# A fused adaLN block on one core: another order of work in the tail, between the last attention layer and the experts

### What is the reference?

```python
x = L0_attn_x                                        # 8 x 512 x 128, f32
h = _layernorm(x) * (1 + ca) + sa
x = x + ga * attention_layers(h)                     # 4 layers, ends in a layernorm
h = _layernorm(x) * (1 + cb) + sb
x = x + gb * ffn(h)

def ffn(x):
    logits = x_tokens @ router_w + router_b
    vals, idx = top_k(softmax(logits), 2)            # 2 of 16 experts
    pos = (cumsum(one_hot(idx)) * one_hot(idx)).sum(axis=1) - 1   # place in the expert
    expert_inputs = zeros((E, C, d)).at[idx_flat, pos_c].add(x_pair)
    expert_outputs = vmap(_mlp)(expert_inputs, w_gate, w_up, w_down)
    gathered = expert_outputs[idx_flat, pos_c] * (vals_flat * within)[:, None]
    return x + _mlp(x, sw_gate, sw_up, sw_down) + output_tokens    # shared expert: _mlp of all tokens
```

### What was edited?

GpSimd does the roots of rows 5 and 6 ahead of most left-over scatters, and its tail takes the roots among the scatters at other points. For rows 5 to 7, VectorE computes the shift (`dve_shift`) where GpSimd did, and row 7 is normalised by ScalarE like rows 5 and 6. Rows 3 and 4 are a routing group of their own, as before, and VectorE goes through it earlier than through row 5's second norm. The drain keeps two intermediate results in SBUF in the place of PSUM's bank 7. The shared expert of rows 0 to 4 is woven between the turns, logits and counts, from the end of the drain on.

```diff
@@ -267,7 +267,7 @@
         COUNTS_AT = (28, 0)
         LOOP_ROWS = 3
         LAST_BANKS = (0, 1, 4, 6)
-        F_BY_ACT, G_BY_ACT = (0, 1, 2, 3, 5, 6), (0, 1, 2, 5, 6)
+        F_BY_ACT, G_BY_ACT = (0, 1, 2, 3, 5, 6, 7), (0, 1, 2, 5, 6, 7)
         ROUTES = ((0, 3), (3, 5), (5, 7), (7, 8))
 
         def due(places, i, s):
@@ -562,12 +562,22 @@
 
         def centred(b):
 
-            return ps[:, 7 if b == B - 1 else 2, :].rearrange("p (n d) -> p n d", n=NT)
+            return ps[:, 7, :].rearrange("p (n d) -> p n d", n=NT)
+
+        def dve_shift(dve, b, name, mean_var, small):
+            dve.wait_ge(q[name + "_rstd"], b + 1)
+            dve.scalar_tensor_tensor(out=small[:, 3, :], in0=mean_var[:, :, 0], scalar=-1.0, in1=small[:, 2, :], op0=ALU.mult,
+                                     op1=ALU.mult).then_inc(q[name + "_shift"], 1)
+
+        def dve_f_shift(dve, b):
+            dve_shift(dve, b, "f", f_mean_var[:, b % 2], f_small[:, b % 2])
+
+        def dve_g_shift(dve, b):
+            dve_shift(dve, b, "g", g_mean_var[:, b % 2], g_small[:, b % 2])
 
         def dve_f_centre(dve, b):
             dve.wait_ge(q["f_mv"], (b + 1) * NT)
-            if b < B - 1:
-                dve.wait_ge(q["h_ready"], b)
+            dve.wait_ge(q["h_ready"], b)
             for n in range(NT):
                 ins = dve.scalar_tensor_tensor(out=centred(b)[:, n, :], in0=X[:, b * NT + n, :], scalar=f_mean_var[:, b % 2, n, 0:1],
                                                in1=mod[:, b, 2, :], op0=ALU.subtract, op1=ALU.mult)
@@ -612,14 +622,14 @@
             wait(pool, q["f_norm"], turns(F_BY_ACT, b - 2))
             wait(pool, q["x2_ready"], b - 1)
             pool_root(pool, b, "f", f_mean_var[:, b % 2], f_small[:, b % 2])
-            if b in F_BY_ACT:
+            if b in F_BY_ACT and b <= LOOP_ROWS:
                 pool_shift(pool, b, "f", f_mean_var[:, b % 2], f_small[:, b % 2], turns(F_BY_ACT, b))
 
         def pool_g_root(pool, b):
             wait(pool, q["g_norm"], turns(G_BY_ACT, b - 2))
             wait(pool, q["h_ready"], b - 1)
             pool_root(pool, b, "g", g_mean_var[:, b % 2], g_small[:, b % 2])
-            if b in G_BY_ACT:
+            if b in G_BY_ACT and b <= LOOP_ROWS:
                 pool_shift(pool, b, "g", g_mean_var[:, b % 2], g_small[:, b % 2], turns(G_BY_ACT, b))
 
         def shift_input(pool, k, s):
@@ -801,17 +811,19 @@
 
         def pool_tail(pool):
 
-            def scatter_row(first_one, last_one):
+            def scatters(first_one, last_one):
                 for n in range(first_one, last_one):
                     pool_scatter(pool, n // 2, n % 2)
 
             late = 2 * LOOP_ROWS * NT
+            scatters(late, late + 2)
+            pool_g_root(pool, 5)
+            scatters(late + 2, late + 4)
+            pool_g_root(pool, 6)
             pool_f_root(pool, 7)
-            scatter_row(late, late + 3)
-            pool_g_root(pool, 6)
-            scatter_row(late + 3, late + 5)
+            scatters(late + 4, late + 9)
             pool_g_root(pool, 7)
-            scatter_row(late + 5, 2 * TILES)
+            scatters(late + 9, 2 * TILES)
 
             for e in range(E):
                 par = e % 2
@@ -850,22 +862,28 @@
             pe.wait_ge(gelu_done, TILES * L)
             pe_turn(pe, 3, ps[:, 3, :])
             pe_logits(pe, 3)
+            pe.wait_ge(y2_done, TILES * L)
+            shared(0)
             pe_turn(pe, 4, ps[:, 3, :])
             pe_logits(pe, 4)
-            pe.wait_ge(y2_done, TILES * L)
+            shared(1)
             pe_counts(pe, 1)
+            shared_down(0)
+            shared(2)
+            shared_down(1)
             pe_turn(pe, 5, ps[:, 3, :])
             pe_logits(pe, 5)
             pe_turn(pe, 6, ps[:, 3, :])
             pe_logits(pe, 6)
-            shared(0)
+            shared(3)
+            shared_down(2)
             pe_counts(pe, 2)
             pe_turn(pe, 7, ps[:, 3, :])
             pe_logits(pe, 7)
-            shared(1)
-            shared_down(0)
+            shared(4)
             pe_counts(pe, 3)
-            for r in range(2, B):
+            shared_down(3)
+            for r in range(5, B):
                 shared(r)
                 shared_down(r - 1)
             shared_down(B - 1)
@@ -921,21 +939,29 @@
                 act.activation(hT_all[:, r * S:(r + 1) * S], ps[:, 4, :], ACT.Copy).then_inc(q["shd_sb"], 1)
 
             act_turned(act, 3, ps[:, 3, :])
+            shared_gates(0)
+            act_turned(act, 4, ps[:, 3, :])
             act_f_norm(act, 5)
-            act_turned(act, 4, ps[:, 3, :])
             act_route(act, 1)
+            act_f_norm(act, 6)
+            shared_gates(1)
+            shared_kept(0)
+            shared_gates(2)
             act_g_norm(act, 5)
-            act_f_norm(act, 6)
+            shared_kept(1)
             act_turned(act, 5, ps[:, 3, :])
             act_g_norm(act, 6)
+            act_f_norm(act, 7)
             act_turned(act, 6, ps[:, 3, :])
             act_route(act, 2)
-            shared_gates(0)
+            act_g_norm(act, 7)
+            shared_gates(3)
+            shared_kept(2)
             act_turned(act, 7, ps[:, 3, :])
-            shared_gates(1)
             act_route(act, 3)
-            shared_kept(0)
-            for r in range(2, B):
+            shared_gates(4)
+            shared_kept(3)
+            for r in range(5, B):
                 shared_gates(r)
                 shared_kept(r - 1)
             shared_kept(B - 1)
@@ -983,44 +1009,52 @@
                 dve.wait_ge(q["ua_ps"], r + 1)
                 dve.tensor_tensor(hid_a[:, :], sil_a[:, :], ps[:, 2, :], ALU.mult).then_inc(q["eha_done"], 1)
 
+            dve_f_shift(dve, 5)
+            dve_f_statistics(dve, 6)
             f_mult(dve, 5)
-            f_add(dve, 5)
-            dve_g_statistics(dve, 5)
-            dve_f_statistics(dve, 6)
             dve_logits_shift(dve, 3, 5)
+            dve_f_shift(dve, 6)
+            shared_hidden(0)
             dve_route_choose(dve, 1, 0)
-            dve_f_statistics(dve, 7)
             dve_route_choose(dve, 1, 1)
             dve_route_weights(dve, 1)
-            g_mult(dve, 5)
+            f_add(dve, 5)
             dve_route_pick(dve, 1)
             dve_route_place(dve, 1)
+            dve_g_statistics(dve, 5)
+            shared_hidden(1)
+            f_mult(dve, 6)
+            f_add(dve, 6)
+            dve_g_statistics(dve, 6)
+            dve_f_statistics(dve, 7)
+            dve_g_shift(dve, 5)
+            shared_hidden(2)
+            dve_g_shift(dve, 6)
+            dve_f_shift(dve, 7)
+            g_mult(dve, 5)
             g_add(dve, 5)
-            f_mult(dve, 6)
-            dve_f_centre(dve, 7)
-            f_add(dve, 6)
-            dve_f_finish(dve, 7)
-            dve_g_statistics(dve, 6)
+            g_mult(dve, 6)
+            g_add(dve, 6)
+            f_mult(dve, 7)
+            f_add(dve, 7)
             dve_g_statistics(dve, 7)
-            g_mult(dve, 6)
-            dve_g_centre(dve, 7)
-            g_add(dve, 6)
-            dve_g_finish(dve, 7)
             dve_logits_shift(dve, 5, 7)
+            dve_g_shift(dve, 7)
             dve_route_choose(dve, 2, 0)
             dve_route_choose(dve, 2, 1)
             dve_route_weights(dve, 2)
+            g_mult(dve, 7)
+            g_add(dve, 7)
             dve_route_pick(dve, 2)
             dve_route_place(dve, 2)
-            shared_hidden(0)
+            shared_hidden(3)
             dve_logits_shift(dve, 7, 8)
-            shared_hidden(1)
             dve_route_choose(dve, 3, 0)
             dve_route_choose(dve, 3, 1)
             dve_route_weights(dve, 3)
             dve_route_pick(dve, 3)
             dve_route_place(dve, 3)
-            for r in range(2, B):
+            for r in range(4, B):
                 shared_hidden(r)
 
             def shared_add(r):
@@ -1323,7 +1357,6 @@
                 wait(pool, xg1_done, tiles - 2)
                 pool.tensor_tensor(X[:, at:at + 2, :], xg1[:, :, :], gains[:, 1, layer:layer + 1, :].to_broadcast([P, 2, D]), ALU.add
                                    ).then_inc(x1_ready, 2)
-                scatter_next(2)
                 root2(last - 2, mv2, var2[:, :], rstd2[:, :])
                 shift_2(last - 2, mv2)
                 wait(pool, mv1_done, tiles)
@@ -1335,13 +1368,13 @@
                 root2(last - 1, last_mean_var, var2[:, :], rstd2[:, :])
                 shift_2(last - 1, last_mean_var)
                 pool_f_root(pool, 4)
+                scale_2(last - 1)
                 root2(last, z_mean_var, z_small[:, 0, :], z_small[:, 2, :])
                 pool_g_root(pool, 4)
-                scale_2(last - 1)
+                pool_f_root(pool, 5)
+                scatter_next(1)
+                pool_f_root(pool, 6)
                 scatter_next(2 * LOOP_ROWS * NT - scattered[0])
-                pool_f_root(pool, 5)
-                pool_g_root(pool, 5)
```

(5 more changed lines are left out.)

### What does the profiler show before the change?

How to read it: one execution, slowest core, us unless ns; L and a number is a source line. 1 busy time by engine, 2 the same in 40 slices (tenths; PEclk the granted TensorE clock), 3 DMA queues, 4 the chain that set the end, 5 groups by cost and what they waited for, 6 DMA issues and landing times. The chain is left out here.

```text
span 1095.1 us, 18589 instructions
## 1 busy us (share of the span) xinstructions
PE 928.4 (85%) x4818; PEld 662.2 (60%) x4818; DVE 833.0 (76%) x2380; ACT 565.1 (52%) x1416; POOL 767.1 (70%) x980
## 2 busy tenths in 40 slices
PE   1677999999999999999989999989979158899970
PEld 0344667666676766666666777666656135677750
DVE  3688888888888888889989888988868573266435
ACT  2335556666656666666667666646544223233320
POOL 3477877776776776777889867768886567157770
PEclk9989999999999999999999999999999558999995
DMA  9993000000000000000000000000000001144439
GB/s 239 271 222 36 1 1 1 2 1 1 1 1 2 1 1 1 1 1 1 1 1 1 1 2 1 1 6 11 12 10 13 12 30 54 40 123 143 138 96 237
DMA packets 67344, 47.15 MB, mean 43 GB/s; under 512 B 22386, under 2 KB 58658, under 8 KB 67114
## 3 DMA queue, kind: packets, MB, share of 16 engines
q1 hardware_dynamic: 52792, 32.77, 12.8%
q0 software_dynamic: 4608, 9.51, 2.6%
q10 hardware_dynamic: 9842, 3.69, 1.4%
HBM read 24.71 MB, written 21.23 MB: 42 GB/s over the span
## 5 line engine op out<-in xcount | busy, mean ns | idle before, releaser
L1210 POOL TENSOR_TENSOR kv<-qk,v 128x1024 f32<-128x1024 f32 x128 | 252.2, 1971 | 4.6 <-DVE qk L1775 4.3
L1382 PE MATMUL ps<-kv,tri 128*128 128x384 f32 (+1 forms) x768 | 247.2, 459 | 0.0
L1781 DVE TENSOR_TENSOR prod<-ps,qk 128x1152 f32<-128x1152 f32 x128 | 173.1, 1353 | 55.5 <-PE ps L1382 55.5
L1382 PEld LDWEIGHTS ps<-kv,tri 128*128 128x128 f32 x768 | 139.5, 195 | 70.3 <-issue 4.7
L1789 DVE TENSOR_REDUCE red<-prod 128x144 f32<-128x1152 f32 x128 | 173.2, 1353 | 4.4
L1431 PE MATMUL ps<-x1T,w 128*128 128x512 f32 x240 | 125.9, 606 | 4.0 <-ACT hT L1614 0.6
L1420 PEld LDWEIGHTS ps<-w,hT 128*128 128x128 f32 x960 | 113.9, 195 | 11.1 <-issue 11.1
L1420 PE MATMUL ps<-w,hT 128*128 128x128 f32 x960 | 118.8, 278 | 0.0
L821 POOL DMA_INDIRECT expert_out_scratch<-kv,dest_u x80 | 77.8, 973 | 54.5 <-DVE kv L1041 32.5
L1585 ACT ACTIVATE rl<-ps 128x256 f32<-128x256 f32 x128 | 48.6, 380 | 123.3 <-PE ps L1370 122.8
L1370 PE MATMUL ps<-wqkv,xT 128*128 128x384 f32 x256 | 108.3, 506 | 0.0
(11 more groups left out here) (265 smaller groups left out, 2133.9 us busy)
## 6 DMA issues: line engine op xcount, KB each, us to landing
kv<-expert_in_scratch SPq DMA_DIRECT2D x16, 330.0 KB, 3.0
expert_in_scratch<-room SPq DMA_DIRECT2D x16, 325.0 KB, 11.7
expert_out_scratch<-room SPq DMA_DIRECT2D x4, 1024.0 KB, 10.9
mod<-mod_scratch SPq DMA_DIRECT2D x1, 2304.0 KB, 9.1
x_wide<-in_L_attn_x_dram SPq DMA_DIRECT2D x8, 256.0 KB, 6.4
ewg<-in_L_ffn_w_gate_dram SPq DMA_DIRECT2D x16, 88.0 KB
expert_out_scratch<-kv,dest_u POOLq DMA_INDIRECT x80
w<-in_L_attn_W_dram SPq DMA_DIRECT2D x1, 1024.0 KB, 9.0
```

The costliest lines, as they stand in the source:

```text
L1210: pool.tensor_tensor(kv[:, n, 0:HD * D].rearrange("p (e h d) -> p e h d", e=HD, h=H), qk[:, n, 1, :].rearrange("p (h d) -> p h d", h=H).un ...
L1382: mm = pe.matmul(ps_cum[:, j, 0:columns], tri[:, :], kv[:, n, j * CB:j * CB + columns], start=True, stop=True)
L1781: dve.tensor_tensor(prod[:, :].rearrange("p (b e c) -> p b e c", b=3, e=3), ps_cum.rearrange("p b (e c) -> p b e c", e=3), qk[:, n, 0, :]. ...
```

### How fast was the old version?

| | |
|---|---|
| median of three runs | 1095.9 us |
| the profiled execution | 1096.96 us, span 1095.1 us |
| busy over the span: TensorE / VectorE / ScalarE / GpSimd | 85% / 76% / 52% / 70% |
| ScalarE's table loads (mean of one) | 1283 ns |
| scatter `expert_in_scratch<-x_wide,scat_u`, 64 of them: issue to landing | 2.3 us |
| load `kv<-expert_in_scratch`, 16 of them: issue to landing | 3.0 us |

### Faster or slower?

Run time went down by 1.8%.

The changed kernel took 1076.0 us (median of four runs, 1074.99 to 1078.6), the kernel before 1096.0 us (four runs, 1095.67 to 1096.72). The ratio is 0.9821, with a 95% interval of 0.9802 to 0.9839: faster by 1.8%. The profiled execution took 1075.55 us, with a span of 1073.7 us, 21.4 us less than before.

What follows compares the result with a forecast made beforehand. TensorE was taken to set the pace, then GpSimd's scatters: 923.3 us plus some 10 of waits, 2.4 landing and 3 load put the first transposes near 938.5, not 954.8, about 16 us sooner; forecast 1080.0 us, range 1072 to 1089.

Steps and rivals of the forecast that it cites:

- TensorE's idle stretch bounds the kernel, and the weaving fills it: TensorE, 9.08 of 38 us busy from 857 to 895, takes shared rows there, ending near 931, about 23 us earlier.
- The scatters become the limit: GpSimd, after row 5's root: 47 scatters, 59.4 us, and five roots, 6.5 us, end at 923.3 us at the earliest.
- Rows 5 to 7 are routed 4 to 6 us sooner: Routing in the tail: rows 5 to 7 come 4 to 6 us sooner, counting the extra vector work between them.
- The first transposes start near 938.5: Start of the experts on TensorE: scatters at 933, plus 2.4 us landing and 3 us load, instead of 954.8.
- Row 5's root: On GpSimd: starts at about 856 us, not 863.59 behind five scatters, and is through near 857.4.
- GpSimd's waits: Added to the scatters' end: some 10 us, for row 3 and 4's places, row 7's statistics and later routes.
- the landing: Between the scatters and the experts' load: 2.4 us for the last scatter to land.
- The expert phase just moves forward: From the first transposes on: the expert phase, itself untouched, moves forward by about 16 us.
- Three more table loads, mostly in slack: ScalarE takes three more table loads of 1.28 us each, mostly in slack.
- The way to the other side: Half-clock woven products delay turns and counts of rows 5 to 7; routes end some 20 us later: 1100 us; slower 0.05.

### Why was the prediction right, and where it was off?

It named 1080.0 us, from 1072 to 1089, with 92% for faster. The kernel took 1076.0 us, from 1096.0. The main cause of the measured outcome is that the shared expert's work went from behind the last row's routing into the stretch in which TensorE idled: without that part, and with all the rest of the change, the kernel took 1094.67 us beside 1097.3 us for the kernel before. The second cause is that GpSimd's roots, and with them all its scatters, came sooner: with the weaving alone it took 1087.55 us, and with the whole change but the roots of rows 5 and 6 behind the left-over scatters 1086.53 us, both beside the same 1097.3 us; the later roots of rows 5 and 6 thus cost almost all that the weaving alone leaves out. What VectorE's shifts and ScalarE's part in row 7 are worth by themselves was not tried. The experts start at the later of two ends, TensorE's shared work and the scatters with their landing and load. Either part alone moves one of them. The gains don't add up: 2.6 us for the early roots and routes alone, 9.8 us for the weaving alone, 20.0 us for both (18.0 us in a second measurement, 1078.27 beside 1096.22 us).

**TensorE's idle stretch bounds the kernel, and the weaving fills it.** Right. From 857 to 895 us TensorE was busy for 9.08 of 38 us before and for 28.57 after. The last shared product ended at 925.9 us; the prediction said 931, from a base of 954.

**The scatters become the limit.** Right, and the step that kept the forecast from being too good. In the changed kernel TensorE waited 5.58 us for the experts' rows, and with eight scatters left out of it it took 1069.53 us beside 1097.3 us for the kernel before, 8 us less than the ratio of the change gives; the transposes of its first expert started 4.1 us sooner and waited for ScalarE's last shared copy.

**Rows 5 to 7 are routed 4 to 6 us sooner.** Too small for row 7's routing. Its turn (the four transposes on TensorE) came 7.1 us sooner (894.47 against 901.53), and its counts 12.0 us sooner (901.45 against 913.42); measured from row 4's turn it is 5.2 and 10.1 us, so the turn is as forecast and the counts are not. Behind the turn, ScalarE and VectorE now take row 7's exponential and choice ahead of the next shared row: the exponential came at 898.44, where it was at 907.66, behind ScalarE's two copies for the next shared row. The prediction's 4 to 6 us had no term for this.

**The first transposes start near 938.5.** They started at 931.52, 7.0 us sooner, and three terms of that sum were mis-sized. Row 5's root was through at 855.56 and not at 857.4: 1.8 us. Only 0.6 of it is the change's, whose drain takes 27.8 us from VectorE's last attention product to row 4's turn (827.31 to 855.10) after 28.4 (828.53 to 856.95); by the other 1.2 us the profiled run stood earlier before anything changed. GpSimd's waits were put at 10 us and measured 6.2 (from 855.56 to the start of the last scatter at 926.37 it is 70.8 us, less 46 steps of 1.263 and 6.5 for the roots): 3.8 us. Even of the 6.2 only 4.0 were waits for VectorE (0.40, 2.11 and 1.48 us); the rest is mostly scatters that took up to 1.57 us and not 0.96. And the landing was counted from the end of the last scatter, while the trace has 2.4 us from its start to the request for the load, and then 2.8 us to the transposes: 1.4 us.

**The expert phase just moves forward.** This was the step that failed. From the first transposes to the end of the span it took 142.2 us after 140.3. TensorE had gone into the experts straight from the shared products, at a granted clock of 1.00. Now it comes to them out of a wait, and from 931 to 936 us the clock is 0.50, 1.2 of 2.4 GHz. The first expert takes 5.51 us in the place of 3.34, which is 2.2 us. With matmuls of no use in that wait the clock stayed at 1.00 and the first expert took 3.31 us. The Trainium skill, "TensorE: Matmul & The Clock Gate", section "Part 1: The HAM clock gate", puts it as "the default state is throttled, and activity releases the throttle"; the trace agrees, with the 0.50 behind the 5.58 us wait and the 1.00 behind the filler. That the whole kernel would get the 2.2 us back is not shown: with the filler it took 1081.5 us beside 1078.27, and with eight scatters left out, where the first expert took 3.34 us, the profiled run still took 141.9 us from the first transposes to the end. In both TensorE waited longer for later experts' rows.

**Three more table loads, mostly in slack.** Right. In the tail there were four before and seven after, of 1.28 us each, and none of the seven stands in the chain that ended last. The Trainium skill, "ScalarE: Activation LUTs", section "What ACT_TABLE_LOAD costs", has about 1283 ns for the load, which the profile shows too, and about 1380 ns of draining beside it, which this trace doesn't: ScalarE ended its normalisation at 857.93 us, loaded at 857.95 and started the exponential at 859.28. Here the measurement decides, 1.3 us a switch.

**The way to the other side,** woven products at half clock that hold up the turns and counts of rows 5 to 7, did not come. Row 1's products did run at 0.50, from 858 us on, but TensorE had done all woven work by the time row 5 was ready, and waited 4.31 us for VectorE before its turn. The counts of rows 5 and 6 did stand behind woven products, 1.7 us (893.84 after VectorE's sum was done at 892.15), but VectorE needed them only at 894.44. The mechanism struck where the weaving was taken out: row 7's turn came 5.5 us sooner after row 4's than in the kernel before, but the shared products behind it ran at 0.50, in 5.5 us in the place of 2.8, and at row 7's counts 1.2 us were left.

The 4 us between forecast and measurement are thus 7 us of a sum that was too careful, less 2 us of clock that it left out, less 1.4 us by which the profiled spans differ more than the medians (21.4 against 20.0; 1.2 us of that stood between the two profiles before the tail began). The mechanism was right, but that the number came so near is in part luck, since the two errors have opposite signs.

### What carries over to other kernels?

When a phase starts at the later of two ends, price both ends ahead of the change, and after it: here one half of the change was worth 3 us alone, the other 10, and both together 20. Work that nothing waits for belongs in an engine's idle stretch even where the stretch is idle for latency and not for want of work; but check whether the engine then idles right ahead of the next dense phase: here TensorE came out of waits of 5.45 to 6.82 us at half clock. Two roots of 1.3 us put behind seven scatters delayed the last scatter by 8.5 us, so in an in-order queue the short links of a long chain go ahead of the bulk.

### What did the runs show that I had not expected?

- A stretch that ends sooner can be worth nothing because of the clock: with the shared expert put back in its old places, the products of its second row took 5.5 us at 0.50, where the kernel before ran them at 1.00 in 2.8 us.
- Two profiles of the same changed kernel stood 3.0 us apart when row 4's turn began (855.10 and 858.11 us), and 0.9 us in the stretch from there to the experts (76.4 and 77.3 us). A comparison by absolute times would have mixed the two.
- With the filler the first expert ran 2.2 us faster, and yet later experts' loads were late by 8.2 us in all in the profiled run, with times from 1074.11 to 1084.33 us. What the loads collided with stays open.
